# Decoder layer: where two absolute sums and three roundings of the feed-forward weights stand

## The edit

The sums over the first two matrices go into ScalarE's program at the head of the last pass of the expert pipeline (n = NGR), and the third into attention's step 0. Steps 1 and 2 have no sum any more. The partition sum, the scales and the three roundings come one step sooner (steps 2, 3, 4), and with them the clips (steps 3, 4, 5).

```diff
--- before.py
+++ after.py
@@ -381,8 +381,8 @@
             jobs.append(([(w_f[:, i, :], C_W + i)], w_f[:, i, :], w_q[:, i, :]))
 
         GATE_UP_JOBS, DOWN_JOB = (2, 3, 4, 5), 6
-        FFN_ABS_AT = {0: 0, 1: 1, 2: 2}
-        FFN_JOB_AT = {3: MOE_JOBS, 4: MOE_JOBS + 1, 5: MOE_JOBS + 2}
+        FFN_ABS_AT = {0: 2}
+        FFN_JOB_AT = {2: MOE_JOBS, 3: MOE_JOBS + 1, 4: MOE_JOBS + 2}
 
         def groups_at(n):
 
@@ -1060,7 +1060,7 @@
                 if back is not None:
                     dve.wait_ge(a_exp, 4 * back + 4)
                     nc.vector.reciprocal(rinv[:, back % 2], rsum[:, back % 2]).then_inc(a_rinv, 1)
-                if p == max(FFN_ABS_AT) + 1:
+                if p == min(FFN_JOB_AT):
                     dve.wait_ge(fwtot_ps, 1)
                     weight_scales(bank[1][:, H + 4:H + 7], C_W, NCOL)
                     dve.wait_ge(wmean_done, 3)
@@ -1239,6 +1239,12 @@
             whole_rows(0)
             rows_transposed(0)
             nc.scalar.activation(tst_act[:, 1:2], magic[:, 0:1], ACT.Silu, scale=0.0).then_inc(act_chain, 1)
+            def ffn_abs_sum(i):
+                act.wait_ge(fw_in, 48)
+                act.wait_ge(wsum_done, C_W + i)
+                nc.scalar.activation(ffn_abs[:, :], w_f[:, i, :], ACT.Abs,
+                                     accum_out=wsum[:, C_W + i:C_W + i + 1]).then_inc(wsum_done, 1)
+
             def hidden_transposed(n):
                 act.wait_ge(e_t2, n + 1)
                 free(act, e_dn, 2 * (n - 1))
@@ -1256,6 +1262,9 @@
                     for t in range(G):
                         nc.scalar.activation(sg[:, b, t, :], bank[0][:, t * I:(t + 1) * I], ACT.Silu,
                                              scale=m1[:, b, 5, t:t + 1]).then_inc(e_sg, 1)
+                if n == NGR:
+                    ffn_abs_sum(0)
+                    ffn_abs_sum(1)
                 if back is not None:
                     b = back % 2
                     act.wait_ge(e_f2, back + 1)
@@ -1383,12 +1392,7 @@
                     free(act, a_wo, last)
                     nc.scalar.activation(relu_sb[:, :], h_sb[:, :], ACT.Relu).then_inc(a_relu, 1)
                 if p in FFN_ABS_AT:
-
-                    i = FFN_ABS_AT[p]
-                    act.wait_ge(fw_in, 48)
-                    act.wait_ge(wsum_done, C_W + i)
-                    nc.scalar.activation(ffn_abs[:, :], w_f[:, i, :], ACT.Abs,
-                                         accum_out=wsum[:, C_W + i:C_W + i + 1]).then_inc(wsum_done, 1)
+                    ffn_abs_sum(FFN_ABS_AT[p])
                 if p in FFN_JOB_AT:
                     less_magic(FFN_JOB_AT[p])
                 if here is not None:
```

## The program it belongs to

```python
def weight_quant(w):
    scale = 1.0 / jnp.clip(jnp.mean(jnp.abs(w)), EPS, None)
    return jnp.clip(jnp.round(w * scale), -1, 1) / scale
def bitlinear(x, w):
    xn = rmsnorm(x)
    ...
    return jnp.einsum('bsi,oi->bso', xq, wq)
h = jax.nn.silu(bitlinear(x, w1)) * bitlinear(x, w2)
return bitlinear(h, w3)
```

## Baseline

| | value |
|---|---|
| median of 3 runs | 296.03 us |
| profiled execution, its own time | 295.14 us |
| its span in the trace | 293.3 us |
| ScalarE (ACT) busy | 222.4 us, 76% |
| VectorE (DVE) busy | 224.3 us, 76% |
| TensorE (PE) busy | 192.0 us, 65% |
| GpSimd (POOL) busy | 150.1 us, 51% |
| VectorE busy between 138 and 152, 152 and 164, 164 and 176 us | 11.32, 11.57, 11.53 us |
| granted TensorE clock between 176 and 188, 188 and 200 us | 0.72, 0.86 |

### One profiled run, no edit

The page is one execution under the profiler, slowest core; times in us unless marked ns, Lnnn a source line. Parts: engine busy times, 40 slices in busy tenths (PEclk is TensorE's granted clock), DMA queues, the critical chain, the costliest instruction groups (busy, mean ns, idle before and its releaser), DMA issues. The chain is left out here.

```text
span 293.3 us, 4485 instructions
## 1 busy us (share of the span) xinstructions
PE 192.0 (65%) x1242; PEld 117.8 (40%) x1242; DVE 224.3 (76%) x637; ACT 222.4 (76%) x492; POOL 150.1 (51%) x272
## 2 busy tenths in 40 slices
PE   0871450254655573948787987986867888878864
PEld 0220440132433351536554654653324455554543
DVE  3658769965888958494989999966678988888653
ACT  1476985788988874667998998569538999998982
POOL 6660067501110146477878833488054877778451
PEclk9995557577677755695999797779879999999999
DMA  6999978391005222124863421000000001100011
GB/s 159 356 352 348 214 205 205 113 390 20 0 20 176 73 88 77 39 86 108 110 107 55 94 69 36 2 2 0 0 0 7 31 21 36 36 22 21 32 38 55
DMA packets 24777, 27.89 MB, mean 95 GB/s; under 512 B 3888, under 2 KB 21808, under 8 KB 24752
## 3 DMA queue, kind: packets, MB, share of 16 engines
q1 hardware_dynamic: 22640, 21.81, 24.0%
q0 software_dynamic: 2112, 5.79, 9.5%
HBM read 21.79 MB, written 5.80 MB: 94 GB/s over the span
## 5 line engine op out<-in xcount | busy, mean ns | idle before, releaser
L521 POOL DMA_INDIRECT raw_region<-expert_rows,tok_slot x32 | 34.1, 1067 | 8.4 <-issue 8.4
L1455 PE MATMUL bank<-ident,work_region 128*128 128x128 f32 x56 | 15.1, 438 | 33.4 <-ACT work_region L1188 33.4
L1555 PE MATMUL bank<-row_region,work_region 128*128 128x512 bf16 x128 | 32.6, 401 | 3.5 <-DVE work_region L999 3.2
L515 POOL TENSOR_TENSOR m<-m,minus_half 128x4 f32<-128x4 f32 x7 | 7.1, 1019 | 47.5 <-DVE m L952 47.5
L1299 ACT ACTIVATE work_region<-bank,work_region 128x512 f32<-128x512 f32 x32 | 22.0, 688 | 11.2 <-PE bank L1555 5.6
L999 DVE TENSOR_TENSOR work_region<-bank,work_region 128x512 f32<-128x512 f32 x32 | 22.0, 691 | 9.4 <-ACT work_region L1299 8.2
L509 POOL DMA_INDIRECT work_region<-centred_rows,slot_tok x12 | 13.1, 1094 | 20.9 <-DVE slot_tok L845 17.6
L1455 PEld LDWEIGHTS bank<-ident,work_region 128*128 128x128 f32 x56 | 7.8, 197 | 39.4 <-ACT work_region L1188 39.4
L1400 ACT ACTIVATE work_region<-bank,work_region 128x256 f32<-128x256 f32 x32 | 14.7, 474 | 7.5 <-DVE work_region L1132 7.5
L1306 ACT ACTIVATE work_region<-work_region,magic 128x1024 f32<-128x1024 f32 (+1 forms) x16 | 19.3, 1204 | 1.5 <-POOL work_region L569 1.5
L1555 PEld LDWEIGHTS bank<-row_region,work_region 128*128 128x128 bf16 x128 | 12.2, 102 | 19.2 <-issue 8.2
(11 more groups left out here) (260 smaller groups left out, 617.0 us busy)
## 6 DMA issues: line engine op xcount, KB each, us to landing
digit_region<-in_L_ffn_w_dram SPq DMA_DIRECT2D x3, 1024.0 KB, 7.4
centred_rows<-row_region SPq DMA_DIRECT2D x1, 2080.0 KB, 15.6
x_sb<-in_x_dram SPq DMA_DIRECT2D x4, 512.0 KB, 7.7
digit_region<-in_x_by_feature_dram SPq DMA_DIRECT2D x4, 512.0 KB, 8.6
raw_region<-in_L_attn_Wg_dram SPq DMA_DIRECT2D x1, 2048.0 KB, 13.6
work_region<-in_ctx_dram SPq DMA_DIRECT2D x8, 256.0 KB, 2.7
out_dram<-work_region SPq DMA_DIRECT2D x16, 128.0 KB, 1.7
expert_rows<-raw_region SPq DMA_DIRECT2D x3, 512.0 KB, 3.2
```

Of the source, the lines that this page charges most:

```text
L521: nc.gpsimd.indirect_dma_start(yg[:, k, j, :], None, y_dram, bass.IndirectOffsetOnAxis(ap=tok_slot[:, k, j:j + 1], axis=0)).then_inc(yg_in ...
L1455: ins = nc.tensor.transpose(bank[4 + t // 2][:, c:c + P], qm[:, n % 2, t, k * P:(k + 1) * P], ident[:, :])
L1555: ins = nc.tensor.matmul(bank[2 * i + u][:, :], fqT[:, n % 2, q, k, :], up_q[u][:, k, i * HALF:(i + 1) * HALF], start=(k == 0), stop=(k == ...
```

## Timing with the edit

New time over old: 1.0206, so slower.

The change took 300.45 us (median of 4 runs, 299.98 to 300.93) against 294.96 us before (4 runs, 293.5 to 298.51): a ratio of 1.0206, interval 1.0157 to 1.0256. In a second, longer comparison it took 299.94 us (6 runs, 299.52 to 300.96) against 296.18 us (23 runs, 292.93 to 298.97), ratio 1.0141, interval 1.0080 to 1.0203. It is slower, though whether by as much as 2% these intervals leave open. Its size needs a word: the ratios leave out the runs more than 1.5% above a kernel's fastest, which for the kernel before is about its upper half. Over all runs of the two later series, which ran on two chips, the kernel before has medians of 297.63 us (25 runs) and 296.18 us (23 runs). So the change costs some 3 to 4 us, and all of its ten runs lie above all of those of the kernel before.

The account below looks back on a forecast made before the run. It took VectorE to bound the touched attention steps: 1.7 us added in steps 2 and 3, 1.97 us returned in steps 5 and 6, about -0.3 us in sum, giving 295.6 us, range 292.8 to 298.2.

Parts of the forecast that it names:

- The two sums fit into ScalarE's idle time in the last expert group and cost nothing: Last expert group: 4.0 us of sums fill ScalarE's 3.95 us hole, the 0.05 to 0.3 us surplus a later 1.38 us.
- Taking them out of attention gives about nothing: Attention steps 1 and 2: step 1 gives about 0.05 us; in step 2 an equally long rounding replaces the sum.
- Step 2 grows by 1.02 us on VectorE, and the scales cancel: Attention step 2: 1.28 us of rounding arrives, 0.26 us hides in VectorE's wait for TensorE; the scales' small operations cancel.
- Steps 2 and 3 together take 1.7 us more and steps 5 and 6 give 1.97 us back: Attention: rounding and clipping add 1.02 + 0.69 us early; 1.28 + 0.69 us return later if VectorE bounds those steps.
- The strongest way to the other side: Attention steps 5 and 6 bound by TensorE: 1.7 us never returned, clock lower for a step or two, about 298.5 us.
- The range, 292.8 to 298.2 us: Whole kernel: range around the forecast 295.6 us; runs of before lay from 293.5 to 298.51 us; within 2% had chance 0.94.

## Review

### Why the prediction was wrong

The main cause of the outcome: with the roundings and clips one step earlier TensorE falls to 1.2 GHz more often in attention and at its end (mean granted clock 0.82 in place of 0.88 between 150 and 235 us), and its slow matmuls then hold up VectorE and ScalarE. With filler matmuls that kept the clock at 0.96 in both kernels, the change took 294.31 us and the kernel before 294.39 us; without them 299.94 and 296.18 us. The runs with and without filler come from two series, in which the kernel before by itself had medians of 297.63 and 296.18 us; even so, the slowest run of the change with filler, 297.19 us, lies under its fastest without, 299.52 us, and with the clock held no cost of the change shows. So the 3 to 4 us hang on the clock.

Point by point:

- *The two sums fit into ScalarE's idle time in the last expert group and cost nothing.* Right: of 3.95 us of idle time 0.17 us were left, and attention's pair 0 stood at 130.10 us against 130.06.
- *Taking them out of attention gives about nothing.* Right: with the sums alone moved, the kernel took 296.8 us against 297.63 us, ratio 1.0011 (0.9952 to 1.0070). In step 1 of the change ScalarE's exponentials simply waited 2.13 us for VectorE where ScalarE had been summing.
- *Step 2 grows by 1.02 us on VectorE, and the scales cancel.* A little low for step 2: its row maxima came 1.72 us later than before, 0.22 us of it from step 1, so 1.5 us arose there, the 1.27 us of rounding and the scales among them. The exponentials came only 0.77 us later, since before they had waited for a sum on ScalarE. With the clock held by filler the added time was given back later, as the next point shows.
- *Steps 2 and 3 together take 1.7 us more and steps 5 and 6 give 1.97 us back, so the sum is -0.3 us.* This is the step that failed. It counted VectorE's work as the only thing that a step is made of, and took TensorE's speed as a constant, at full clock in step 3. Steps 2 and 3 took 2.64 us more (0.54 + 2.10), since TensorE's matmuls there ran at half clock, 7.08 us in place of 3.92 for the same ones. And steps 5 and 6 gave back nothing: +1.52 and -0.48 us, together 1.04 us more, as the clock was low again in step 5. When the first fall was prevented by filler in step 2 alone, step 3 took 9.30 us and the kernel 298.04 us. The sum of VectorE's work was sound where the clock held: with filler in both kernels, the change took 1.35 us more in steps 2 to 4 and 1.60 us less in steps 5 to 7, -0.17 us from pair 0 to pair 7. (296.03 us less 0.3 us is 295.7 us; the forecast said 295.6.)
- *The strongest way to the other side: steps 5 and 6 are bound by TensorE, the clock settles lower for a step or two, 298.5 us.* The lower clock is what came, but at another place, for another reason and larger. It was looked for only where the clock was already low, and of the 2.5 us above the kernel before some 0.8 us were set down for it from no row; step 3 alone took 2.10 us more. It began in step 3, whose clock before was 1.00: ahead of it the wait for VectorE's statistics rose from nothing to 1.43 us, in front of the 1.02 us that TensorE waited there for ScalarE in both kernels. The kernel before has nearly the same two gaps one step later, 1.27 and 1.03 us, and its clock then fell to 0.64 in step 4 (162 to 166 us); the rows to price the fall from stood in its trace.
- *The range, 292.8 to 298.2 us, taken from three runs of before.* Its spread was read as noise about one value. It goes with the clock: in 25 runs of the kernel before, those with a mean granted clock of 0.833 to 0.839 took 293.3 to 293.6 us and those at 0.790 to 0.799 took 298.5 to 298.9 us. The mean over a whole run is a rough guide only: at 0.804 to 0.814 the kernel before took 294.8 to 298.5 us and the change 299.7 to 301.0 us; where the clock is low counts too. A change that shifts work between engines can move the odds among such runs, or, as here, lead every time to long times (ten runs, 299.52 to 300.96 us).

The Trainium skill, "TensorE: Matmul & The Clock Gate", section "The HAM clock gate (the "warmup" mystery)", says that the slow clock is the default and that activity lifts it, and that the monitor runs free of the kernel's start, so that the same kernel differs from run to run. This case agrees that one kernel differs from run to run: the kernel before spread over 6 us (292.93 to 298.97) with its clock. Where the monitor stood when a run began, no run here shows. For the ramp, the slow matmuls until the clock has risen, the same page gives a penalty of under 1% of a typical kernel's span. What these runs show is another thing, a clock that falls again and again, and it spreads the runs of one kernel over 2%.

What stays open: what exactly makes the clock fall. In both traces of the change it is low in steps 3, 5 and 7 and up in steps 4 and 6, and the gaps go with this: ahead of the slow steps TensorE was idle for 1.43 and 1.02, 1.40 and 1.02, 1.14 and 1.64 us, while behind a slow step, in which TensorE is last, it did not wait for VectorE's statistics, and at most 0.31 us for ScalarE. But the size of the gaps alone does not tell. The kernel before kept its clock at 1.00 in step 2 behind gaps of 0.74 and 1.03 us, and with only the first rounding and its clip brought forward it fell to 0.57 in the same step behind gaps of 0.89 and 0.80 us; there the clock was up in step 3 and low again in step 4, and four runs spread from 295.87 to 300.78 us. Nor was it tried to bring the roundings forward and keep the clips in their old steps; how the gaps share out between the two is not known.

### What to carry to other kernels

Where two engines alternate and TensorE's granted clock moves between its two levels, don't add up the moved work alone: look at which of TensorE's gaps it widens, price the step behind it at the lower clock from rows that the trace already has, and let the spread of the runs, read beside their clock, say how close the kernel stands to that edge. Where gaps of a microsecond can't be closed, a few matmuls that nobody reads may pay: here about 2 us of them in each of five steps made the change 5.6 us faster. In the kernel before they took the longest times away (293.62 to 295.20 us in place of 292.93 to 298.97), by the medians 1.8 us, though the interval of the ratio reaches 1.0000, and its fastest runs got no faster. Put them behind whatever another engine waits for: ahead of such a matmul they gave 297.64 us. Work moved into true idle time of another stage is free, and gains nothing if its old place was a wait too.

### What the hardware showed

- Matmuls of a step at the two levels: 128x256 with phi 0.65 and 1.12 us for four records, scores 1.13 and 2.07 us for eight, transposes 1.04 and 1.92 us for eight. Instructions on VectorE and ScalarE kept their lengths (the two maxima 1.29 us, an exponential 0.47 us in both).
- TensorE's busy time hides its clock: from 152 to 160 us it was 6.77 us in the change, at a clock of 0.59, and 6.72 us in the kernel before, at 1.00. What differed was the time ahead of it, where TensorE stood idle for 1.43 and 1.02 us with 0.38 us of matmuls between them, and for 1.03 us alone in the kernel before.
- More work on TensorE, with the work of the other engines unchanged, made the change faster, 294.31 us in place of 299.94. In the kernel before, with the partition sum also moved ahead of the filler, it gave 294.39 us in place of 296.18, which is not clear of noise.
